# A decoder layer on one core: the turns and the values' products of a head put in one run, a third bank for turns, and a second bank for y

### Which function is being tuned?

```python
def attn(x, w_qkv, b_qkv, w_out, b_out):
    qkv = einsum('bsd,od->bso', x, w_qkv) + b_qkv
    q, k, v = (z.reshape(B, S, 32, 32) for z in split(qkv, 3, axis=-1))
    scores = einsum('bqhd,bkhd->bhqk', q, k) / sqrt(32) + alibi
    scores = where(causal, scores, -1e9)
    out = einsum('bhqk,bkhd->bqhd', softmax(scores), v).reshape(B, S, 1024)
    return einsum('bsd,od->bso', out, w_out) + b_out

x = layernorm(x + attn(x, ...))
x = layernorm(x + xattn(x, ctx, Wq, bq, Wk, bk))     # softmax(Q K' / 32) times ctx
x = layernorm(x + (silu(x Wgate') * (x Wup')) Wdown')
```

### What was edited?

On TensorE, within each head's part of a step: the turns of v (first head) come ahead of the head's turns, and the values' products come straight behind the turns instead of at the end. At the second and third head (`AT_ONCE`) the third piece of turns is put into the bank misc, straight behind the first two; at the first and fourth it stays where it was. The turns of the attention's output wait for misc to be read. In the dense stage y is turned into two banks by turns, and VectorE's splits of a are interleaved with its additions of y.

```diff
+    AT_ONCE = (1, 2)
+    def flip_bank(j, k):
+        return misc if k == 2 and j in AT_ONCE else flip[k]
...
-            wait(pe, pt_done, h * 3 + (1 if k == 2 else 0))
+            wait(pe, pt_done, h * 3 + (1 if k == 2 and j not in AT_ONCE else 0))
...
                 if j == 3 and has(s, -2):
                     pe.wait_ge(att_done, (s - 1) * 2)
                     pe.wait_ge(v_rest_done, min(s, UNITS) if isinstance(s, int) else s)
+                    if has(s, -1):
+                        pe.wait_ge(pt_done, (h - 2) * 3 + 3)
...
-                if flips:
-                    flip_piece(h - 1, (j - 1) % 2, 0)
-                    flip_piece(h - 1, (j - 1) % 2, 1)
-                if not (isinstance(s, int) and s == 1 and j == 0):
-                    project_next(3)
                 if j == 0 and has(s, -1):
                     pe.wait_ge(v_t_done, s)
...
-                if scores:
-                    score_piece(h, j, 1 - par, 2)
-                if not (isinstance(s, int) and s == 1 and j == 0):
-                    project_next(3)
                 if flips:
-                    flip_piece(h - 1, (j - 1) % 2, 2)
-                project_next(6)
+                    flip_piece(h - 1, j, 0)
+                    flip_piece(h - 1, j, 1)
+                    if j in AT_ONCE:
+                        if j == 1:
+                            pe.wait_ge(v_rest_done, s)
+                        flip_piece(h - 1, j, 2)
                 if has(s, -1 if j >= 2 else -2):
...
                     last.then_inc(o_done, 1)
+                if not (isinstance(s, int) and s == 1 and j == 0):
+                    project_next(3)
+                if scores:
+                    score_piece(h, j, 1 - par, 2)
+                if not (isinstance(s, int) and s == 1 and j == 0):
+                    project_next(3)
+                if flips and j not in AT_ONCE:
+                    flip_piece(h - 1, j, 2)
+                project_next(6)
...
-    y_ps = banks[4]
+    y_ps = [banks[4], banks[5]]
...
-        for n in range(AR):
-            split_a(n)
-        for n in range(3):
+        split_a(0)
+        split_a(1)
+        add_y(0, 0, 0)
+        split_a(2)
+        add_y(0, 1, 1)
...
+        split_a(AR + 3)
+        for n in range(EARLY, C):
             add_y(0, n, n)
...
-            wait(pe, y_added, w)
+            wait(pe, y_added, w - 1)
```

More of the change, by code:

```diff
@@ L397, in step @@
                             wait(act, o_done, h - 1)
-                        nc.scalar.activation(pt_half[HI][:, (j - 1) % 2, lo:hi], flip[k][:, 0:hi - lo],
+                        nc.scalar.activation(pt_half[HI][:, (j - 1) % 2, lo:hi], flip_bank(j, k)[:, 0:hi - lo],
                                              ACT.Copy, scale=PROB_UP).then_inc(pt_hi_done, 1)
@@ L516, in pt_lo @@
             dve.wait_ge(pt_hi_done, h * 3 + k + 1)
-            nc.vector.scalar_tensor_tensor(out=pt_half[LO][:, (j - 1) % 2, lo:hi], in0=flip[k][:, 0:hi - lo],
+            nc.vector.scalar_tensor_tensor(out=pt_half[LO][:, (j - 1) % 2, lo:hi], in0=flip_bank(j, k)[:, 0:hi - lo],
                                            scalar=PROB_UP, in1=pt_half[HI][:, (j - 1) % 2, lo:hi],
@@ L621, in score_piece, with flip_piece @@
             last.then_inc(scored, 1)
-        def flip_piece(h, slot, k):
+        def flip_piece(h, j, k):
             if k == 0:
                 pe.wait_ge(exp_done, h + 1)
-            wait(pe, pt_done, h * 3 + (1 if k == 2 else 0))
+            wait(pe, pt_done, h * 3 + (1 if k == 2 and j not in AT_ONCE else 0))
             lo, hi = PIECE_AT[k]
             for col in range(lo, hi, P):
-                last = nc.tensor.transpose(flip[k][:, col - lo:col - lo + P], probs[:, slot, col:col + P], ident)
+                last = nc.tensor.transpose(flip_bank(j, k)[:, col - lo:col - lo + P],
+                                           probs[:, (j - 1) % 2, col:col + P], ident)
             last.then_inc(flipped, 1)
@@ L971, in add_y @@
             cols = resid[:, b * TB:b * TB + TB, resid_cols(n)]
-            nc.vector.tensor_tensor(cols, y_ps[:, :].rearrange("p (t c) -> p t c", t=TB), cols, ALU.add).then_inc(y_added, 1)
+            nc.vector.tensor_tensor(cols, y_ps[w % 2][:, :].rearrange("p (t c) -> p t c", t=TB), cols, ALU.add).then_inc(y_added, 1)
         def block_lo(q, n, p):
@@ L1016, in norm_part @@
                                             ALU.subtract, ALU.mult).then_inc(x1_done, 1)
-        for n in range(AR):
-            split_a(n)
-        for n in range(3):
+        split_a(0)
[3 more added lines that the diff above has]
+        add_y(0, 1, 1)
+        split_a(3)
+        add_y(0, 2, 2)
+        split_a(AR)
+        add_y(0, 3, 3)
+        split_a(AR + 1)
+        add_y(0, 4, 4)
+        split_a(AR + 2)
+        add_y(0, 5, 5)
+        split_a(AR + 3)
+        for n in range(EARLY, C):
             add_y(0, n, n)
@@ L1026, in vector @@
         nc.vector.memset(ones[:, :], 1.0).then_inc(ones_done, 1)
[L1027 to L1034, removed]
         for n in range(C):
@@ L1094, in flip_y @@
                 pe.wait_ge(y_done, w - EARLY + 1)
-            wait(pe, y_added, w)
+            wait(pe, y_added, w - 1)
             for t in range(TB):
                 source = y_early[:, w, P * t:P * t + P] if early else y_t[:, p, P * t:P * t + P]
-                last = nc.tensor.transpose(y_ps[:, P * t:P * t + P], source, ident)
+                last = nc.tensor.transpose(y_ps[p][:, P * t:P * t + P], source, ident)
             last.then_inc(y_flipped, 1)
```

### What does the profiler show before the change?

One profiled execution on the slowest core, in us unless ns is written; L12 is line 12 of the kernel. 1 busy time (PEld: TensorE's weight loads), 2 busy tenths in 40 slices (PEclk: granted clock), 3 DMA queues, 4 the chain that ended last, 5 costly groups with the idle time before them and its releaser, 6 DMA issues.

```text
span 1528.0 us, 24293 instructions
## 1 busy us (share of the span) xinstructions
PE 1506.2 (99%) x8336; PEld 1103.9 (72%) x8336; DVE 667.6 (44%) x1435; ACT 663.7 (43%) x1367; POOL 350.7 (23%) x250
## 2 busy tenths in 40 slices
PE   7999999999999999999999999999999999999998
PEld 5788888888887788888888885544468844444786
DVE  5767777777774638722233564321210042121012
ACT  5677777787885333223235432311123322111332
POOL 5455455454662333444100000000000000000000
PEclk9999999999999999999999999999999999999999
DMA  8456465464663423232233331222222314222122
GB/s 268 130 145 168 106 159 150 124 172 116 175 192 128 162 83 97 83 124 96 83 97 87 87 89 56 83 82 70 82 59 72 90 56 151 69 82 82 49 76 97
DMA packets 67511, 167.12 MB, mean 109 GB/s; under 512 B 9968, under 2 KB 9968, under 8 KB 67440
## 3 DMA queue, kind: packets, MB, share of 16 engines
q1 hardware_dynamic: 67440, 166.18, 36.9%
HBM read 124.19 MB, written 8.39 MB: 87 GB/s over the span
## 4 chain that ended last, share of the span: by engine, by line
PE 96%; DVE 1%; ACT 1%; issue 1%; DMA 0%; POOL 0%; DVEq 0%; POOLq 0%
PE bank L1673 25%; PE bank L608 19%; PE bank L1084 15%; PE bank L1717 12%; PE bank L1384 11%; PE bank L629 5%; PE bank L693 3%; PE bank L619 3%; PE bank L1729 1%; PE bank L1402 0%; PE bank L658 0%; PE bank L1098 0%; PE bank L671 0%; PE bank L1106 0%; ACT probs L429 0%
## 5 line engine op out<-in xcount | busy, mean ns | idle before, releaser
L1673 PE MATMUL bank<-x2t_hi,gu 128*128 128x512 f16 x896 | 339.6, 379 | 0.0
L1673 PE MATMUL bank<-x2t_lo,gu 128*128 128x512 f16 x896 | 339.6, 379 | 0.0
L608 PE MATMUL bank<-t_hi,w_hi 128*128 128x512 f32 x432 | 185.3, 429 | 8.1 <-DVE t_lo L484 8.1
L608 PE MATMUL bank<-t_lo,w_hi 128*128 128x512 f32 x432 | 171.0, 396 | 0.0
L608 PE MATMUL bank<-t_hi,w_lo 128*128 128x512 f32 x432 | 170.4, 394 | 0.0
L287 POOL TENSOR_TENSOR w_lo<-w_raw,w_hi 128x1024 fp32r<-128x1024 f32 x53 | 127.8, 2412 | 169.0 <-ACT w_hi L341 169.0
L1673 PEld LDWEIGHTS bank<-x2t_hi,gu 128*128 128x128 f16 x896 | 87.7, 98 | 105.5 <-issue 0.5
L1673 PEld LDWEIGHTS bank<-x2t_lo,gu 128*128 128x128 f16 x896 | 87.7, 98 | 105.0
L1717 PE MATMUL bank<-wd,h_hi 128*128 128x512 f32 x416 | 162.2, 390 | 0.0
L1717 PE MATMUL bank<-wd,h_lo 128*128 128x512 f32 x416 | 161.9, 389 | 0.0
L1583 DVE SCALAR_TENSOR_TENSOR gated<-bank,gated 128x512 f32<-128x512 f32 x56 | 38.7, 692 | 245.4 <-PE bank L1673 245.4
(11 more groups left out here) (147 smaller groups left out, 2532.4 us busy)
## 6 DMA issues: line engine op xcount, KB each, us to landing
stack<-qk SPq DMA_DIRECT2D x256, 128.0 KB, 2.4
gu<-in_gate_up SPq DMA_DIRECT2D x56, 512.0 KB, 3.5
w_raw<-in_wqkv SPq DMA_DIRECT2D x48, 512.0 KB, 4.8
dw_raw<-in_dense SPq DMA_DIRECT2D x42, 512.0 KB, 3.4
ctx_raw<-in_ctx SPq DMA_DIRECT2D x64, 256.0 KB, 2.7
wd_raw<-in_down SPq DMA_DIRECT2D x56, 256.0 KB, 2.7
x_raw<-in_x_t SPq DMA_DIRECT2D x16, 256.0 KB, 4.2
att_t_scratch<-att_t SPq DMA_DIRECT2D x16, 256.0 KB, 5.0
```

The lines of the kernel that those rows point to most:

```text
L608: last = nc.tensor.matmul(proj[(par + kind) % 2][:, :], w_half[a][:, kind, c, :], x_half[b][:, batch, c, :], start=(n % (3 * C) == 0), sto ...
L1673: last = nc.tensor.matmul(bank[:, :], gu[:, p, g, c, :], x2t_half[half][:, b, c, :], start=(c == 0 and half == HI), stop=(c == C - 1 and h ...
```

### How fast was the old version?

| | |
|---|---|
| measured | 1531.86 us (1531.54 to 1532.88) |
| profiled execution | 1529.79 us, span 1528.0 us |
| TensorE busy | 1506.2 us (99%) |
| VectorE, ScalarE busy | 667.6 us (44%), 663.7 us (43%) |
| GpSimd busy | 350.7 us (23%) |
| chain that ended last | TensorE 96% |
| TensorE busy, 100 to 520 us (attention) | 417.27 of 420 us |
| same stretch, ScalarE, VectorE | 305.11 us, 291.96 us |

### Did it help?

Run time went up by 1.6%.

The changed kernel takes 1557.23 us (median of 6 runs, 1556.24 to 1558.67) against 1531.86 us: 1.6% slower, ratio 1.0164 (95% interval 1.0154 to 1.0175). The forecast was 1540 us, range 1533 to 1546: the right side, with a third of the size.

A forecast was written before the change was run, and what follows sets the result against it. The prediction took TensorE to bound the attention stage. From 1531.9 us it added 11 (v turns) and 2 (other heads), and took off 3 (seams) and 2.3 (y bank): 1539.6, say 1540 us, range 1533 to 1546.

The forecast's parts named there:

- The wait at the v turns: At a unit's first head, TensorE waits for ScalarE's v_t: 0.7 to 0.8 us in 15 units, 11 us lost.
- The other heads: Heads after a unit's first lose 0.73 us of slack; exponentials a little late there cost some 2 us in all.
- The seams: Attention on TensorE: fewer changes between kinds of work, 0.06 us each, give back some 3 us, at most 6.
- The y bank: Dense stage: the doubled y bank takes away the single wait of 2.3 us of the first y turns.
- The strongest way to the other side: Attention: ScalarE's chain starts earlier, or seams of 0.1 us or more go; no wait, 1526 us; chance of faster 0.13.

### Why was the prediction right in direction and wrong in size?

**The main cause.** Moving the values' products (20 matmuls, 0.72 us) from the end of a head's part of a step to straight behind the turns took them out of the stretch in which ScalarE makes the exponentials for the next turns. TensorE, which before ran through a unit without a gap, now stops there for ScalarE. With this move alone the kernel before went to 1556.74 us; with it alone undone the changed kernel took 1531.68 us. With TensorE's new order kept, but ScalarE's exponentials made earlier (two weight splits taken out of their way, and GpSimd's halves held off VectorE), it took 1531.12 us. In the middle of the stage 1.51 of the 1.95 us a unit came back by this, and there the kernel before had no idle time on TensorE that earlier exponentials could have saved. So most of the loss is not the order on TensorE by itself; it is the lateness of the exponentials under that order. Some 0.4 us a unit stayed with the new order. The moved splits without the new order were not run, so the gain that they bring at the ends of the stage, in the first unit above all, is not told apart.

The early v turns are the smaller part, and the parts do not simply add. With the v turns alone put back, the changed kernel took 1549.59 us, 7.6 us less. The third piece of turns in the bank misc and the second y bank together give about as much back: with them added to the moved values' products, 1556.74 us became those 1549.59 us.

**The wait at the v turns: mechanism right, size too small.** The prediction said that the v turns, moved ahead, would wait for ScalarE at a unit's first head. It set ScalarE's 4.12 us from the last turns to v_t against 3.40 us of TensorE's work, and took 0.7 to 0.8 us in each of 15 units, 11 us. ScalarE's 4.12 us stayed to the hundredth. TensorE's work was 3.28 us (264.84 to 268.12), mostly because scores that no longer stand behind the values' products take 0.46 us instead of 0.54. So the idle time was 0.9 us; with the restart below, 1.1 us, some 17 us in all.

**The other heads: the step that failed.** The prediction gave them 2 us in all, for exponentials that come a little late. Idle time ahead of the turns was 0.31 us at the fourth head and 0.10 us at the third (medians over the units); at the second the turns were held up by some 0.1 us without idle time. The two stops have a restart on top: together some 0.95 us a unit, 14 us in 15 units. The prediction priced the longest wait by rows and put the three others down as "some 2 us" without doing the same sum for them. The chain to the exponentials at the fourth head has a weight split in it as well, and there too it came out longer than TensorE's own work (chain of waits after, then TensorE's timeline):

```profile
257.91 1.05 ACT w_hi L347
258.96 2.20 ACT probs L435 x8
261.16 0.04 issue
```

```profile
261.20 1.10 PE L635 MATMUL bank<-consts,probs 128*128 128x128 f32 x8 [0.31 <-ACT probs L435]
```

**The restart: a term that was missing.** The prediction had no price for starting TensorE again after a stop. Eight turns that run straight on take 0.87 us in the chain of waits; the same eight after a stop take 1.10 us. From the run with the splits moved and held (no stop), and from the changed kernel (after 0.31 us of idle time), chain of waits each:

```profile
276.65 0.87 PE bank L641 x8
```

```profile
261.20 1.10 PE bank L635 x8
```

So a stop costs its idle time and 0.23 us more, and so do four v turns (0.66 us instead of 0.44) and ten turns (1.31 instead of 1.09). Of the 1.95 us a unit, about 1.3 are idle time, about 0.8 are restarts, and about 0.15 came back. The Trainium skill, "TensorE: Matmul & The Clock Gate", section "Single matmul latency", gives the latency of a single bf16 matmul of N columns at 2.4 GHz as 398 + N cycles. If the 398 cycles are what a restart costs, an estimate from the page is 0.17 us; the trace has 0.23 us for these fp32 turns, and the trace decides.

**The seams.** The prediction expected 3 us back from fewer changes between kinds of work; its own figures (0.06 us at 64 heads, and as much again at half of them) come to 5.8 us, which it took as the most. The scores gave 0.08 us back, but three products behind the values' products take 0.77 us instead of 0.70: the seam moved rather than went. What is left is the 0.15 us a unit above, worked out as a remainder, some 2 us in 15 units.

**The y bank.** The prediction took the single wait of 2.3 us away; the dense products became 2.4 us shorter. Right.

**The sum.** 17 us and 14 us, less 2 us, come to the 29 us by which attention grew; less 2.4 us of the dense stage it is the 26.7 us of the spans. That the first sum meets 29 us is in part luck, since it takes 15 like units. Directly read, the 13 units in the middle grew by 25.1 us together, and the other 4.0 us lie at the ends of the stage, where one new wait of 2.1 us of the values' products for VectorE's o_sum stands.

The strongest way to the other side, as the prediction put it (ScalarE starts earlier than read, or seams of 0.1 us or more go), happened on neither count: ScalarE's chain had its old length, and the seams stayed.

### What carries over to other kernels?

Where one engine is busy throughout, its order of work is also the cover for the other engines' chains: before moving a block, add up for each consumer what work is left between the event that starts its chain and the point that needs its end, and do it for all consumers, not for the tightest alone. Count a stop of TensorE as its idle time and a restart (0.23 us here). When work on ScalarE is moved, look at what it releases on GpSimd, and which VectorE operation that will meet.

### What did the runs show of the hardware that was not expected?

A VectorE operation on 128x4 numbers took 1.8 to 2.25 us instead of 0.17 us while GpSimd ran a subtraction of 128x1024 from SBUF, and ended within 0.03 us of GpSimd's end; so it went 31 of 64 times. That was in the kernel in which ScalarE's two weight splits were moved ahead. The addition of the bias just before neg_top reads a PSUM bank; it started under the same subtraction (267.07 against 266.98) and kept its time, 0.42 us. Holding GpSimd until neg_top was done, with nothing else changed, moved that kernel from 1567.58 to 1531.12 us.
